# Softmax sums of four slots turned at once and spread through DRAM, in a fused attention and ternary layer

### Which function is being tuned?

```python
def attn(x, ...):                       # heads of dh = 32
    q, k, v = ...                       # x @ w.T + b, split by heads
    scores = q @ k.T * scale + bias     # -inf where |i - j| > 128
    attn = softmax(scores, axis=-1)
    return (attn @ v).reshape(B, S, D) @ wo.T + bo

x = x + attn(layernorm(x), ...)
x = x + ternary_ffn(layernorm(x), ...)
```

### Which lines change?

The reciprocal sums of four slots are kept in one tile of 16 columns (`inv_sum[P, HG, JOIN]`). In every fourth slot TensorE turns that tile once into the bank of the products, ScalarE copies the 16x128 result out, SyncE stores it to DRAM and reads it back with each row repeated for 32 partitions into `inv_wide`. The bank is free for the products only after ScalarE's copy. `repeat` on GpSimd, the turn of its result and the extra 128 columns of VectorE's copy are gone, except for the last four slots, where GpSimd spreads the sums and TensorE turns them as before, with one more copy by ScalarE. In the slot that holds the products, `normalise` moves from ahead of the four maxima to behind two of them and a copy, and ScalarE's split from the start of the slot to behind two exponentials and both of its copies.

```diff
-        PT_W = HG * WIN + P
+        PT_W = HG * WIN
...
-        inv_sum = sb("inv_sum", [P, 2, HG], F32)
-        spread = sb("spread", [P, 2, HG, DH], F32)
+        inv_sum = sb("inv_sum", [P, HG, JOIN], F32)
+        inv_wide = sb("inv_wide", [P, JOIN * P], F32)
+        inv_rows = sb("inv_rows", [P, P], F32)
...
+        def sums_turned(n):
+
+            return n // JOIN if n % JOIN == 0 and n > 0 else None
...
+            def spread_sums(k):                                          # SyncE
+                sp.wait_ge(inv_copied, k)
+                flat = out_rows[(k - 1) * P:(k - 1) * P + JOIN * HG * P // D, :].rearrange("a d -> (a d)")
+                sp.dma_start(flat.rearrange("(j p) -> j p", p=P), inv_rows[0:JOIN * HG, :]).then_inc(inv_out, 16)
+                sp.wait_ge(inv_out, 16 * k)
+                sp.wait_ge(att_done, k - 1)
+                wide_rows = flat.rearrange("(h c) -> h c", h=HG).unsqueeze(1).to_broadcast([HG, DH, JOIN * P])
+                sp.dma_start(inv_wide[:, :], wide_rows).then_inc(inv_spread, 16)
...
-                for s, kind, i, u in us:
+                for s in range(SLOTS):
+                    if sums_turned(c * SLOTS + s):
+                        spread_sums(sums_turned(c * SLOTS + s))
...
-            def repeat(n, parity):                                       # GpSimd
-
-                pool.wait_ge(inv_done, n + 1)
-                pool.wait_ge(turned, count((n - 1) * HG))
-                hold(pool)
-                nc.gpsimd.tensor_copy(spread[:, parity, :, :], inv_sum[:, parity, :].unsqueeze(2).to_broadcast([P, HG, DH])
+            def end_repeat(g):
+
+                pool.wait_ge(inv_done, BLOCKS * GROUPS - JOIN + g + 1)
+                nc.gpsimd.tensor_copy(end_spread[:, g, :, :], inv_sum[:, :, g].unsqueeze(2).to_broadcast([P, HG, DH])
                                       ).then_inc(spread_done, 1)
...
+            def keep_sums(k):                                            # ScalarE
+                act.wait_ge(inv_turned, k)
+                act.wait_ge(inv_out, 16 * (k - 1))
+                nc.scalar.copy(inv_rows[0:JOIN * HG, :], o_bank[0:JOIN * HG, 0:P]).then_inc(inv_copied, 1)
...
-                    if s % GROUPS == 1 and not (first and q == 0):
-                        att_split(c * CB - 1 + q, (q + 1) % 2, previous_out(c, first, last, q))
                     if has_previous:
                         copy_even(n - 1, 1 - parity, 0, keys_before)
                     exponential(n, parity, 0, keys)
+                    if sums_turned(n):
+                        keep_sums(sums_turned(n))
                     if x_in_slot(s, last) is not None:
                         x_split(c, x_in_slot(s, last), unit_in(c, first, last, s - 1)[2])
                     exponential(n, parity, 1, keys)
                     if has_previous:
                         copy_even(n - 1, 1 - parity, 2, keys_before)
+                    if s % GROUPS == 1 and not (first and q == 0):
+                        att_split(c * CB - 1 + q, (q + 1) % 2, previous_out(c, first, last, q))
...
             def normalise(k):                                            # VectorE
                 b, g = k * JOIN // GROUPS, k * JOIN % GROUPS
                 dve.wait_ge(pv_done, k + 1)
-                dve.wait_ge(out_dve, (k + 1) * JOIN * DVE_COPIES)
+                if k + 1 < QUADS:
+                    dve.wait_ge(inv_spread, 16 * (k + 1))
+                else:
+                    dve.wait_ge(spread_kept, 1)
...
-                    if joined(n):
-                        normalise(n // JOIN - 1)
                     if has_previous:
                         invert(n - 1, 1 - parity)
                     maximum(n, parity, 0, keys)
                     maximum(n, parity, 1, keys)
                     if has_previous:
                         copy_odd(n - 1, 1 - parity, 1, keys_before)
+                    if joined(n):
+                        normalise(n // JOIN - 1)
                     maximum(n, parity, 2, keys)
                     maximum(n, parity, 3, keys)
...
-                if h == HG - 1:                                          # TensorE, in turn
-                    pe.wait_ge(spread_done, n + 1)
-                    last = nc.tensor.transpose(t_bank[1][:, WIN:WIN + P],
-                                               spread[:, parity, :, :].rearrange("p h d -> p (h d)"), ident[:, :])
...
                     if joined(n):
                         pe.wait_ge(stat_copied, min(c + 1 + (s > STAT_SLOT), CHUNKS - 1))
+                        pe.wait_ge(inv_copied, n // JOIN)
                         for k in range(n - 1 - JOIN, n - 1):
                             attend(k)
                     score(n, c, q, g, half, phase, keys)
                     if has_previous:
                         turn(n - 1, 1 - parity, 0, keys_before)
                         turn(n - 1, 1 - parity, 1, keys_before)
+                    if sums_turned(n):
+                        k = sums_turned(n)
+                        pe.wait_ge(inv_done, n)
+                        pe.wait_ge(att_done, k - 1)
+                        nc.tensor.transpose(o_bank[0:JOIN * HG, 0:P], inv_sum[:, :, :].rearrange("p h g -> p (h g)"),
+                                            ident[:, :]).then_inc(inv_turned, 1)
```

More of the change, by code:

```diff
@@ L207, in preln_block_kernel @@
         inv_done = sem("inv_done")
+        inv_turned = sem("inv_turned")
+        inv_copied = sem("inv_copied")
+        inv_out = sem("inv_out")
+        inv_spread = sem("inv_spread")
         spread_done = sem("spread_done")
+        spread_turned = sem("spread_turned")
+        spread_kept = sem("spread_kept")
         turned = sem("turned")
@@ L328, in preln_block_kernel @@
         y_out = [v[:, i, :] for i in range(Y_OUT)]
-        wide = spread[:, 0, :, :].rearrange("p h d -> p (h d)")
+        wide = inv_wide[:, 0:P]
+        end_spread = x_row[:, :].rearrange("p (g h d) -> p g h d", g=JOIN, h=HG)
         int_rows = [att[:, i, :, :].rearrange("p g r -> p (g r)").bitcast(BF16)[:, j * D:(j + 1) * D]
@@ L334, in preln_block_kernel @@
         y_bank_m = [banks[Y_BANKS + 2 + i] for i in range(Y_BANKS)]
+        QUADS = BLOCKS * GROUPS // JOIN
+        def sums_turned(n):
+            return n // JOIN if n % JOIN == 0 and n > 0 else None
         def joined(n):
@@ L431, in step @@
                 us = units(c, first, last)
-                for s, kind, i, u in us:
+                for s in range(SLOTS):
+                    if sums_turned(c * SLOTS + s):
+                        spread_sums(sums_turned(c * SLOTS + s))
+                    if not any(t == s for t, _, _, _ in us):
+                        continue
+                    kind, i, u = next((kind, i, u) for t, kind, i, u in us if t == s)
                     if s in ROW_SLOTS and c + 2 < CHUNKS:
@@ L620, in step @@
                         rstd(c + 2)
-                    if not (first and s == 0):
-                        repeat(c * SLOTS + s - 1, (s - 1) % 2)
                     done = unit_in(c, first, last, s - 1)
@@ L648, in _ @@
             steps(pool, step)
-            repeat(BLOCKS * GROUPS - 1, 1)
+            for g in range(JOIN):
+                end_repeat(g)
             residual(BLOCKS - 1, 1)
@@ L768, in _ @@
             copy_even(last_slot, last_slot % 2, 2, END)
+            act.wait_ge(spread_turned, 1)
+            act.wait_ge(att_done, QUADS - 1)
+            nc.scalar.copy(inv_wide[:, :], banks[0][:, :]).then_inc(spread_kept, 1)
             att_split(BLOCKS - 1, 1, previous_out(CHUNKS, False, True, 0))
@@ L917, in copy_odd @@
                 lo, hi = keys[0] * P, keys[1] * P
-                if h == HG - 1:
-                    hi = WIN + P
                 nc.vector.tensor_copy(probs_t[:, n % JOIN, h * WIN + lo:h * WIN + hi], t_bank[1][:, lo:hi]).then_inc(out_dve, 1)
@@ L923, in invert @@
                 dve.wait_ge(exp_done, (n + 1) * HG)
-                nc.vector.reciprocal(inv_sum[:, parity, :],
+                if n % JOIN == 0:
+                    dve.wait_ge(inv_turned, n // JOIN)
+                nc.vector.reciprocal(inv_sum[:, :, n % JOIN],
                                      row_sum[:, parity * HG:(parity + 1) * HG]).then_inc(inv_done, 1)
@@ L940, in normalise @@
                 dve.wait_ge(pv_done, k + 1)
-                dve.wait_ge(out_dve, (k + 1) * JOIN * DVE_COPIES)
+                if k + 1 < QUADS:
+                    dve.wait_ge(inv_spread, 16 * (k + 1))
+                else:
+                    dve.wait_ge(spread_kept, 1)
                 nc.vector.tensor_tensor(att[:, b % 2, g:g + JOIN, :],
                                         o_bank[:, g * P:(g + JOIN) * P].rearrange("p (g r) -> p g r", r=P),
-                                        probs_t[:, :, HG * WIN:PT_W], ALU.mult).then_inc(att_done, 1)
+                                        inv_wide[:, :].rearrange("p (g r) -> p g r", r=P), ALU.mult).then_inc(att_done, 1)
```

(5 more changed lines are left out.)

### Where does the old version spend its time?

One profiled execution on the slowest core, in us unless ns is written; L12 is line 12 of the kernel. 1 busy time (PEld: TensorE's weight loads), 2 busy tenths in 40 slices (PEclk: granted clock), 3 DMA queues, 4 the chain that ended last, 5 costly groups with the idle time before them and its releaser, 6 DMA issues.

```text
span 1605.0 us, 45138 instructions
## 1 busy us (share of the span) xinstructions
PE 1570.7 (98%) x16278; PEld 1234.1 (77%) x16289; DVE 1158.1 (72%) x3597; ACT 1151.8 (72%) x3084; POOL 684.6 (43%) x787
## 2 busy tenths in 40 slices
PE   8999999999999999999999999999999999998698
PEld 7778888787787888777777888778777888786354
DVE  5767777686767767686777768776776767678587
ACT  5677777767776776777777676767777777776487
POOL 5544353545445353444535354443535344333100
PEclk9999999999999999999999999999999999999799
DMA  6210212121111202111121202102120111000498
GB/s 219 65 48 28 74 41 67 35 74 48 48 54 47 74 29 66 48 54 48 47 74 42 70 32 74 47 28 74 48 74 34 61 41 41 29 28 28 158 399 310
DMA packets 59002, 116.48 MB, mean 73 GB/s; under 512 B 5160, under 2 KB 5280, under 8 KB 58784
## 3 DMA queue, kind: packets, MB, share of 16 engines
q1 hardware_dynamic: 58784, 113.59, 20.8%
HBM read 79.96 MB, written 33.62 MB: 71 GB/s over the span
## 4 chain that ended last, share of the span: by engine, by line
PE 94%; ACT 2%; DVE 1%; issue 1%; POOL 1%; DMA 0%; SPq 0%; POOLq 0%; DVEq 0%; ACTq 0%
PE bank L1180 22%; PE bank L1086 15%; PE bank L1088 15%; PE bank L1087 14%; PE bank L1165 11%; PE bank L1199 10%; PE bank L1288 4%; PE bank L1184 2%; PE bank L1278 1%; PE bank L1285 1%; ACT queries_hi L671 0%; ACT kq L673 0%; DMA probs_t<-in_L_attn_wk_dram 0%; POOL x_in L593 0%; ACT probs L720 0%
## 5 line engine op out<-in xcount | busy, mean ns | idle before, releaser
L720 ACT ACTIVATE probs<-probs,neg_max 128x384 f32<-128x384 f32 (+1 forms) x1024 | 609.9, 599 | 7.0 <-DVE neg_max L934 5.5
L934 DVE CUSTOM_DVE_ANT_0 probs<-bank,mask 128x384 f32<-128x384 f32 (+1 forms) x1024 | 509.3, 535 | 55.5 <-PE bank L1165 47.5
L1180 PE MATMUL bank<-ident,probs 128*128 128x128 f32 x2944 | 420.8, 278 | 6.8 <-ACT probs_t L713 3.5
L1180 PEld LDWEIGHTS bank<-ident,probs 128*128 128x128 f32 x2944 | 332.0, 141 | 97.2 <-issue 52.7
L713 ACT COPY probs_t<-bank 128x384 f32<-128x384 f32 (+1 forms) x512 | 237.3, 463 | 215.3 <-PE bank L1180 204.6
L920 DVE COPY probs_t<-bank 128x384 f32<-128x384 f32 (+2 forms) x512 | 312.2, 610 | 91.8 <-PE bank L1184 88.9
L585 POOL COPY spread<-inv_sum 128x128 f32<-128x128 f32 x256 | 74.8, 292 | 634.1 <-DVE inv_sum L924 456.2
L720 ACT ACTIVATION_READ_ACCUMULATOR probs<-probs,neg_max 128x1 f32 x1024 | 194.6, 190 | 0.0
L1199 PE MATMUL bank<-probs_t,v 128*32 128x128 f32 x5888 | 175.3, 275 | 0.8 <-ACT probs_t L713 0.8
L1199 PEld LDWEIGHTS bank<-probs_t,v 128*32 128x32 f32 x5888 | 157.6, 110 | 24.0 <-issue 22.7
L942 DVE TENSOR_TENSOR att<-bank,probs_t 128x512 f32<-128x512 f32 x64 | 44.3, 692 | 174.8 <-PE bank L1199 173.1
(11 more groups left out here) (138 smaller groups left out, 2994.2 us busy)
## 6 DMA issues: line engine op xcount, KB each, us to landing
x_res<-in_L_attn_x_dram SPq DMA_DIRECT2D x65, 256.0 KB, 2.7
out_dram<-x_res SPq DMA_DIRECT2D x64, 256.0 KB, 2.0
out_dram<-v SPq DMA_DIRECT2D x32, 512.0 KB, 6.9
x_in<-in_x_turned_dram SPq DMA_DIRECT2D x15, 1024.0 KB, 5.5
x_row<-in_L_attn_x_dram SPq DMA_DIRECT2D x57, 256.0 KB, 2.9
ternary<-out_dram SPq DMA_DIRECT2D x15, 512.0 KB, 4.1
probs<-out_dram SPq DMA_DIRECT2D x12, 512.0 KB, 6.1
probs_t<-out_dram SPq DMA_DIRECT2D x12, 512.0 KB, 6.2
```

The source lines that it names most:

```text
L720: nc.scalar.activation(probs[:, j, cols], probs[:, j, cols], ACT.Exp, bias=neg_max[:, j:j + 1], scale=-1.0, accum_out=row_sum[:, j:j + 1]) ...
L934: nc.vector.tensor_tensor_reduce(out=probs[:, j, cols], in0=scores[h][:, cols], in1=mask[:, cols], scale=-SCALE, scalar=FAR, op0=ALU.add, ...
L1180: last = nc.tensor.transpose(t_bank[h % 2][:, j * P:(j + 1) * P], probs[:, parity * HG + h, j * P:(j + 1) * P], ident[:, :])
```

### How fast was the old version?

| | |
|---|---|
| time, median of 3 | 1607.4 us |
| profiled execution: its time, its span | 1606.76 us, 1605.0 us |
| TensorE busy (matmul) | 1570.7 us, 98% |
| TensorE weight loads | 1234.1 us, 77% |
| VectorE busy | 1158.1 us, 72% |
| ScalarE busy | 1151.8 us, 72% |
| GpSimd busy | 684.6 us, 43% |
| chain that ended last | 94% TensorE, 2% ScalarE, 1% VectorE, 1% GpSimd |
| granted TensorE clock, mean | 0.993 of full speed |

### What did the forecast say?

The prediction took TensorE to set the pace: about 28 us of turns removed, 7 us of new turns and about 1 us at the end put in, net minus 20 us, the rest off the path. It gave 1588 us, range 1583 to 1600.

### Faster or slower?

The kernel needs nearly the same time, 0.35% more.

The changed kernel takes 1610.86 us, the median of 7 runs (1608.03 to 1621.89), against 1607.12 us of the kernel before (7 runs, 1605.19 to 1608.06). The ratio is 1.0035, with a 95% interval of 1.0018 to 1.0051: a little slower, clear of the noise, where 1588 us was forecast. The profiled execution took 1608.03 us (span 1606.2), the fastest of the seven, so its trace shows less of the loss than the median run has.

A forecast was written before the change was run, and what follows sets the result against it.

The forecast's parts named there:

- TensorE's bound: From about 100 to 1480 us the waits run almost wholly through TensorE; each removed turn saves 0.11 us.
- The net of the turns: On TensorE, turns removed in 256 slots save about 28 us, 63 new ones cost 7, the end about 1: minus 20.
- The rest stays off the path by my reading.: In slots holding products, DRAM detour and moved split cost nothing; GpSimd's subtraction ends a few tenths of a us early.
- the detour's values: Sums back from DRAM some 9 us after the slot began, about 1 us ahead of the normalisation at about 10.
- The rival that was named: Late DRAM values or split hold 63 output units 0.5 us each: 32 us on, 20 saved, 1619 us; slower, chance 0.09.

### Why was the prediction wrong?

**The main cause.** The removed turns did pay, 23.8 us (1582.3 us against 1606.1, with the multiplication by a tile that is always ready, so that the products are not normalised, and split and normalisation in the old order). Two costs took it back. ScalarE's split, moved from idle time into a full stretch, holds up ScalarE's copies out of the projection bank, and TensorE waits for that bank: 15.3 us, shown by moving the split alone on top of that kernel (1597.6 us). And the reciprocals come back from DRAM too late: about 12 us, shown from both ends, as a ready tile in the changed kernel brought it to 1597.8 us and a read issued without waiting for the store to 1598.5 us. Each run is taken against the runs of the kernel before beside it: -23.8, +15.3 and +12 leave about +3.5 us; measured were 1610.9 us against 1607.1. (That they add up is by construction, as each of these runs is one step from the next; the early read is the check from outside.) The split's place alone would have left about 1598 us, inside the range of 1583 to 1600; late values on top of it carried the time out.

**TensorE's bound: right.** The forecast said that TensorE sets the pace and that a removed turn is worth 0.11 us. In nine of a chunk's sixteen slots the trace shows just that, 5.04 us before and 4.93 after.

**The net of the turns, 20 us: right in kind, sized too small.** It measured 23.8 us. Most of the rest stands in slots 0 and 12 of a chunk, which the sum had at nothing, a turn out and a turn in; with the ready tile in the old places they got 0.08 to 0.09 us shorter each.

**The step that failed: "The rest stays off the path by my reading."** The forecast followed the moved split only to its reader: GpSimd's subtraction would end about half a us ahead of the output unit, "that leaves a few tenths of a us". That chain did hold: in slot 6 of a chunk, the kind of slot that the forecast had looked at, the subtraction ended 0.53 us ahead of the unit in the mean of the changed kernel's trace, and by 1.0 to 1.1 us in slots 2, 10 and 14. What the forecast didn't follow is what stands behind the split on ScalarE itself. Two exponentials and the two copies of the K or Q projection come after it, and the output unit needs the bank that those copies empty. With the moves alone put into the kernel before, ScalarE ran without a gap from the split to the last copy, the unit started 0.26 us later, and the kernel took 1616.8 us, 10.7 more. (The same two moves cost 15.5 us where the turns are gone. Slots 2, 10 and 14 then take 5.38, 5.46 and 5.38 us, against 5.37, 5.47 and 5.36 with the turns in place: ScalarE sets their pace, and what the removed turn would have saved there is lost too. 48 units at 0.11 us would be 5.3 us, and the difference is 4.8.)

The slack was read from one pair of slots, and it was the wrong pair. The forecast's rows showed slots 5 and 6 of a chunk, the only pair of the four in which a V projection stands ahead of the output unit; VectorE empties its bank, and ScalarE has no copies to make. In the other three pairs there was no slack in the kernel before: the output unit already began within 0.10 to 0.15 us of the end of ScalarE's second copy, and 1.47 us or more after the slot's scores, against 1.36 in slot 6. "Perfetto Trace Analysis" of the Trainium skill says, under the Tensor Engine instruction in "Per-engine timelines", that ScalarE works strictly in the order of its queue. The trace agrees: nothing behind the split overtook it, from 736.94 to 739.92 us with the moves alone in the kernel before.

**The other half of that step, the detour's values, there "some 9 us after that slot began": too early.** Its terms: copy out 3 us into the slot, store 2 us, read under 4.1 us, since a broadcast of twice the bytes took that. In the trace after, the copy was right (2.55 us in the slot at 718.61), but the store took 1.38, 2.81 and 2.74 us and the read 7.13, 4.66 and 5.19 us in three round trips one after another. The slot that began at 718.61 had its values at 729.71, 11.1 us in; the normalisation's place came about 10 us in, as forecast. Over the whole trace the store took 1.38 us in the median, less than the 2 us of the forecast, but 2.5 us or more in 15 of 63; of the 15 round trips that stand on the chain, 11 had such a store, 2.74 to 3.41 us, and all 15 had a read of 4.66 to 7.13. So the read was undersized in all of these and the store in most, and the normalisation waited in 21 places of 63, 16.8 us in all. "DMA: Bandwidth & Descriptors" of the Trainium skill says, in "Anatomy of one DMA" and of transfers that GpSimd issues, that most of a transfer's fixed cost is the confirmation that the last byte has landed, "a surprisingly long delay especially when the write target is HBM". This store is issued by SyncE, and its trace does not show that: of a store of 1.38 us the last packet had ended 1.01 us behind the issue, and of one of 3.41 us 2.30.

**The rival that was named** (late values or the later split hold the units back, 1619 us at 0.5 us for each of 63) had both causes and the right outcome, by another path: the units were held by the bank that they write, not by the split that they read. In 48 units, not 63, the split alone costs about 0.34 us (slots 2, 10 and 14 at 5.37, 5.46 and 5.38 us, against 5.06, 5.09 and 5.05 with the split in its old place). It was given a chance of 0.09, and the range ended at 1600.

**What stays open.** Why the read takes 4.7 to 7.1 us was not tried, nor why some stores take 2.5 us and more. Executions of the changed kernel spread over 14 us, where the runs with timely values spread over 4 to 6. The granted clock goes with it in part: its mean was 0.986 in the slowest execution and 0.991 in the median of the seven, against 0.994 to 0.995 in the median of the runs with timely values. By an estimate from these means, 0.3% of 1600 us, some 5 of the 12 us that are put down to lateness would be a lower clock; whether the late values bring it about was not shown.

### What carries over to other kernels?

When an instruction moves on an in-order engine, follow what stands behind it on that engine as well as its reader, and ask whose buffers those later instructions free. Idle time in front of an instruction can be the cheapest place for it: here a 0.62 us split was free in a wait of 158 us and cost 15 us in a full stretch. Read slack in each kind of slot, not in one: the slot that was looked at was the only kind that had it.

### What did the runs show of the hardware?

The repeating read of 256 KB was slow also when it had the queue nearly to itself. From the kernel after, stretches of such reads (us, busy time of the engines, then granted clock, DMA share, GB/s):

```profile
722.60:729.70 7.10, 7.10 (x129) 5.86 (x129) 2.76 (x9) 4.10 (x11) 2.55 (x3) 1.00 0.70 167
747.80:752.40 4.60, 4.60 (x110) 4.05 (x99) 1.12 (x5) 2.19 (x7) 1.30 (x1) 1.00 0.15 57
```

In the second the 16 DMA engines were busy 15% of the time and moved 57 GB/s, and the read took 4.66 us, while a plain load of the same 256 KB lands in 2.7 us in the median. In the first the 1 MB load of a later chunk's input, issued 0.59 us behind the read, was under way too, and the read took 7.13 us. "DMA: Bandwidth & Descriptors" of the Trainium skill says, in "Why a DMA increments its semaphore by 16 and not by 1", that the number of DMA engines in a transfer is the largest, up to 16, that divides the slowest dimension of both sides. This read has 4 rows outermost at its source, which would be 4 engines of 16; a share of 0.15 is below that, which agrees but doesn't prove it, as no run changed that shape.
